# Key and query diagonals from one product per block, the query norm summed with the output norm

**Profile.** The page is one execution under the profiler, slowest core; times in us unless marked ns, Lnnn a source line. Parts: engine busy times, 40 slices in busy tenths (PEclk is TensorE's granted clock), DMA queues, the critical chain, the costliest instruction groups (busy, mean ns, idle before and its releaser), DMA issues. The chain is left out here.

```text
span 580.8 us, 26541 instructions; the slowest of 8 cores (563.8 to 580.8 us)
## 1 busy us (share of the span) xinstructions
PE 494.6 (85%) x11364; PEld 405.3 (70%) x11364; DVE 390.1 (67%) x1026; ACT 289.8 (50%) x703; POOL 234.3 (40%) x320
## 2 busy tenths in 40 slices
PE   4757989889897989898989897989899879858985
PEld 3646777677686767787878776878677767647763
DVE  1766868887586779687877895777778747132334
ACT  3642546864445466755464665555556444521110
POOL 3041553345354543364555542546355555200000
PEclk9876989999699999899999997999999989677878
DMA  7994011121212111212121111011100000000000
GB/s 174 285 273 112 2 48 41 29 68 30 65 31 76 30 58 29 67 31 67 31 76 32 58 29 58 29 59 31 58 13 21 5 21 3 2 1 2 0 0 19
DMA packets 23541, 30.02 MB, mean 52 GB/s; under 512 B 4672, under 2 KB 16000, under 8 KB 23424
## 3 DMA queue, kind: packets, MB, share of 16 engines
q1 hardware_dynamic: 23424, 28.31, 16.8%
HBM read 28.04 MB, written 0.26 MB: 49 GB/s over the span
## 5 line engine op out<-in xcount | busy, mean ns | idle before, releaser
L1312 POOL TENSOR_TENSOR ksuf<-ksuf,totals 128x256 f32<-128x256 f32 x96 | 69.6, 725 | 194.8 <-PE bank L423 194.8
L1026 DVE SCALAR_TENSOR_TENSOR conv<-bank,conv_all,conv 128x253 f32<-128x253 f32 (+2 forms) x288 | 124.7, 474 | 9.8 <-ACT conv L754 2.2
L369 PE MATMUL bank<-hT,w_qkv 128*128 128x256 f32 x384 | 106.1, 423 | 1.5 <-issue 1.2
L369 PEld LDWEIGHTS bank<-hT,w_qkv 128*128 128x128 f32 x384 | 75.9, 208 | 13.8 <-issue 1.6
L1073 DVE TENSOR_TENSOR kq<-kq,totals 128x512 f32<-128x512 f32 x96 | 73.5, 766 | 15.2 <-PE bank L423 15.1
L423 PE MATMUL bank<-kq,ksuf 128*32 128x32 f32 (+2 forms) x2944 | 69.6, 208 | 9.8 <-issue 7.5
L423 PEld LDWEIGHTS bank<-kq,ksuf 128*32 128x32 f32 (+1 forms) x2944 | 53.4, 118 | 29.0 <-issue 24.4
L754 ACT ACTIVATE conv<-bank,conv_all 128x256 f32<-128x256 f32 x96 | 40.3, 472 | 43.4 <-PE bank L369 43.0
L799 ACT ACTIVATE X_low<-bank 128x64 f32<-128x64 f32 x64 | 14.5, 226 | 65.7 <-PE bank L476 65.6
L476 PE MATMUL bank<-X_low,IP_low 32*32 32x16 f32 x2048 | 31.6, 182 | 14.9 <-issue 9.6
L1092 DVE COPY_PREDICATED low<-masks_low,bank 128x128 f32<-128x128 int32 x80 | 28.1, 351 | 21.8 <-PE bank L423 21.7
(11 more groups left out here) (156 smaller groups left out, 1000.9 us busy)
## 6 DMA issues: line engine op xcount, KB each, us to landing
w_qkv<-in_w_qkv SPq DMA_DIRECT2D x48, 256.0 KB, 3.8
w_o<-in_wo SPq DMA_DIRECT2D x16, 256.0 KB, 2.8
w<-in_w SPq DMA_DIRECT2D x3, 1024.0 KB, 10.6
g_b<-in_g_b SPq DMA_DIRECT2D x16, 128.0 KB, 2.2
f_b<-in_f_b SPq DMA_DIRECT2D x12, 128.0 KB, 3.9
gate_T<-in_gate SPq DMA_DIRECT2D x1, 704.0 KB, 12.2
up_T<-in_up SPq DMA_DIRECT2D x1, 704.0 KB, 11.9
down_T<-in_down SPq DMA_DIRECT2D x1, 640.0 KB, 11.7
```

The costliest lines, as they stand in the source:

```text
L369: mm = pe.matmul(PJ[i % 2][:, e * S:(e + 1) * S], w_qkv[:, s % 2, i, k, e * HD:(e + 1) * HD], hT[:, k, :], start=(k == 0), stop=(k == KD - 1))
L1026: op = dve.scalar_tensor_tensor(out=acc, in0=PJ[i % 2][:, e * S:(e + 1) * S - back], scalar=conv_all[:, i, head, TAPS - 1 - back:TAPS - ba ...
L1312: pool.tensor_tensor(view, view, right.unsqueeze(2).to_broadcast([P, right.shape[1], m]), ALU.mult).then_inc(ks_up, 1)
```

**Starting point.**

| | before |
|---|---|
| median of three runs (lowest to highest) | 580.2 us (579.79 to 582.11) |
| the profiled execution | 582.56 us, span 580.8 us |
| spans of the eight cores | 563.8 to 580.8 us |
| TensorE, matmuls: busy, number recorded | 494.6 us (85%), 11364 |
| TensorE, weight loads (beside the matmuls) | 405.3 us (70%), 11364 |
| VectorE | 390.1 us (67%) |
| ScalarE | 289.8 us (50%) |
| GpSimd | 234.3 us (40%) |

**Reference program.**

```python
q = _short_conv(h @ wq, conv_q).reshape(bsz, seq, H, HD)      # silu inside
k = _short_conv(h @ wk, conv_k).reshape(bsz, seq, H, HD)
...
def _l2norm(x, eps=1e-06):
    return x * jax.lax.rsqrt(jnp.sum(x * x, axis=-1, keepdims=True) + eps)
q = _l2norm(q) * scale                                        # scale = HD ** -0.5
k = _l2norm(k)
...
def step(St, inp):
    qt, kt, vt, gt, bt = inp
    St = St * jnp.exp(gt)[..., None]
    err = jnp.einsum('bhk,bhkv->bhv', kt, St)
    St = St + bt[..., None, None] * kt[..., None] * (vt - err)[..., None, :]
    return (St, jnp.einsum('bhk,bhkv->bhv', qt, St))
...
og = o * jax.nn.sigmoid(gate)
og = og * jax.lax.rsqrt(jnp.mean(og * og, axis=-1, keepdims=True) + EPS)
o = (og * onorm_w).reshape(bsz, seq, P)
x = x + o @ wo
```

**Change tried.** The activated k and q are now put in one tile `kr` of three planes: plane 1 holds q, planes 0 and 2 hold k of even and odd steps, so that k and q always lie side by side. `sums` makes one product per 32-column block, of k with the two planes (64 columns), and VectorE masks both diagonals with one instruction into `low` and adds up the one for k. The square of k is no longer formed. The square of q is formed by ScalarE into one of four buffers, scaled by a constant, and `z_sums` adds it on TensorE to the squares of the output, in the same accumulation; `sq_eps` is gone.

```diff
@@ -40,8 +41,9 @@
 IK = -(-INTER // P)
 LASTI = INTER - (IK - 1) * P
 BIG = 1e17
+Q_BUFFERS = 4
+Q_SCALE = 2 * HD * EPS ** 0.5
 GAP = 8
-QK = 2 * CH * GAP
...
@@ -121,7 +123,7 @@
     dt_all = sb("dt_all", [P, H])
     negA_all = sb("negA_all", [P, H])
     beta_all = sb("beta_all", [P, H, TILES])
-    low = sb("low", [P, LOW + 2, CH * BLK])
+    low = sb("low", [P, LOW + 4, CH * BLK])
...
     conv = sb("conv", [P, 3, COLS])
-    ksuf = sb("ksuf", [P, 2, COLS])
-    q_silu = sb("q_silu", [P, COLS])
+    kr = sb("kr", [P, 3, COLS])
     v_silu = sb("v_silu", [P, COLS])
     kq = sb("kq", [P, 4, 2, COLS])
-    prods = sb("prods", [P, 2, COLS])
+    q_sq = sb("q_sq", [P, Q_BUFFERS, COLS])
...
-    sq_eps = sb("sq_eps", [P, 4, CH])
...
@@ -376,19 +376,14 @@
                     pe.wait_ge(low_copied, 2)
                     pe.wait_ge(beta_tanh, 1)
                     pe.wait_ge(const_set, 3)
-                pe.wait_ge(squares_ready, s + 1)
+                pe.wait_ge(silu_ready[0], s + 1)
+                pe.wait_ge(silu_ready[1], s + 1)
                 need(pe, y_added, 2 * (s - 2))
                 for n in range(CH):
-                    for a in range(3):
-                        for b, rows in enumerate(blocks):
-                            if a < 2:
-                                c = GAP * (CH * a + n)
-                                mm = pe.matmul(MB[1][rows, c:c + GAP], block_cols(prods[:, a, :], n, b), ones[:, :],
-                                               start=True, stop=True)
-                            else:
-                                c = QK + n * BLK
-                                mm = pe.matmul(MB[1][rows, c:c + BLK], block_cols(ksuf[:, s % 2, :], n, b),
-                                               block_cols(q_silu, n, b), start=True, stop=True)
+                    for b, rows in enumerate(blocks):
+                        both = kr[:, s % 2:s % 2 + 2, n * P + b * BLK:n * P + (b + 1) * BLK]
+                        mm = pe.matmul(MB[1][rows, 2 * n * BLK:2 * (n + 1) * BLK], block_cols(kr[:, 2 * (s % 2), :], n, b), both,
+                                       start=True, stop=True)
                 mm.then_inc(sums_mm, 1)
...
@@ -556,11 +551,14 @@
             def z_sums(s):
 
                 pe.wait_ge(ssq_ready, s + 1)
+                pe.wait_ge(squares_ready, s + 1)
                 pe.wait_ge(k_ready, capped(s + 2))
                 for n in range(CH):
                     for b, rows in enumerate(blocks):
-                        mm = pe.matmul(MB[1][rows, n * GAP:(n + 1) * GAP], block_cols(z_sq, n, b), ones[:, :],
-                                       start=True, stop=True)
+                        pe.matmul(MB[1][rows, n * GAP:(n + 1) * GAP], block_cols(z_sq, n, b), ones[:, :],
+                                  start=True, stop=False)
+                        mm = pe.matmul(MB[1][rows, n * GAP:(n + 1) * GAP], block_cols(q_sq[:, s % Q_BUFFERS, :], n, b),
+                                       ones[:, :], start=False, stop=True)
                 mm.then_inc(ssq_mm, 1)
...
@@ -766,16 +764,14 @@
                     need(act, kq_init, s)
                 if i == 2:
                     need(act, v_turned, s)
-                dst = (ksuf[:, s % 2, :], q_silu[:, :], v_silu[:, :])[i]
+                dst = (kr[:, 2 * (s % 2), :], kr[:, 1, :], v_silu[:, :])[i]
                 act.activation(dst, conv[:, i, :], ACT.Silu).then_inc(silu_ready[i], 1)
 
             def squares(s):
 
-                act.wait_ge(silu_ready[0], s + 1)
                 act.wait_ge(silu_ready[1], s + 1)
-                need(act, sums_mm, s)
-                act.activation(prods[:, 0, :], ksuf[:, s % 2, :], ACT.Square)
-                act.activation(prods[:, 1, :], q_silu[:, :], ACT.Square).then_inc(squares_ready, 1)
+                need(act, ssq_mm, s - Q_BUFFERS + 1)
+                act.activation(q_sq[:, s % Q_BUFFERS, :], kr[:, 1, :], ACT.Square, scale=Q_SCALE).then_inc(squares_ready, 1)
...
                 need(act, o_mm, s - 3)
                 for b, rows in enumerate(blocks):
                     op = act.activation(BT[rows, s % 4, :].rearrange("p (n i) -> p n i", n=CH)[:, :, rows],
-                                        low[rows, LOW + s % 2, :].rearrange("p (n i) -> p n i", n=CH), ACT.Copy)
+                                        low[rows, LOW + 1 + s % 2, :].rearrange("p (n i) -> p n i", n=CH), ACT.Copy)
...
@@ -1037,13 +1033,15 @@
                 need(dve, rho_ready, s)
                 need(dve, x_init, s)
                 need(dve, bt_full, s - 1)
-                kk, qq = (MB[1][:, GAP * CH * a:GAP * CH * (a + 1)].rearrange("p (n g) -> p n g", g=GAP)[:, :, 0]
-                          for a in range(2))
-                qk = MB[1][:, QK:QK + CH * BLK].rearrange("p (n i) -> p n i", n=CH)
-                dve.tensor_scalar(sk[:, :], kk, EPS, None, ALU.add)
-                dve.tensor_scalar(sq_eps[:, s % 4, :], qq, EPS, 4 * HD * EPS, ALU.add, ALU.mult)
-                dve.tensor_tensor(low[:, LOW + s % 2, :].rearrange("p (n i) -> p n i", n=CH), qk,
-                                  eye_blocks[:, :].unsqueeze(1).to_broadcast([P, CH, BLK]), ALU.mult).then_inc(bt_init, 1)
+                both = MB[1][:, 0:2 * CH * BLK].rearrange("p (n a i) -> p n a i", n=CH, a=2)
+                first, kk = LOW + 2 * (s % 2), LOW + 3 * (s % 2)
+                dve.tensor_tensor(low[:, first:first + 2, :].rearrange("p a (n i) -> p n a i", n=CH), both,
+                                  eye_blocks[:, :].unsqueeze(1).unsqueeze(1).to_broadcast([P, CH, 2, BLK]), ALU.mult
+                                  ).then_inc(bt_init, 1)
+                dve.drain()
+                dve.tensor_reduce(sk[:, :], low[:, kk, :].rearrange("p (n i) -> p n i", n=CH), AX.X, ALU.add)
+                dve.drain()
+                dve.tensor_scalar(sk[:, :], sk[:, :], EPS, None, ALU.add)
                 dve.drain()
                 dve.reciprocal(rk[:, :], sk[:, :])
                 dve.drain()
...
-                out, mask = low[:, l:LOW + q + 1:LOW + q - l, :], masks_low[:, l, :]
+                out, mask = low[:, l:LOW + q + 2:LOW + 1 + q - l, :], masks_low[:, l, :]
...
@@ -1164,10 +1162,8 @@
 
                 dve.wait_ge(ssq_mm, s + 1)
                 need(dve, f_ready, s)
-                dve.scalar_tensor_tensor(out=f_arg[:, :],
-                                         in0=MB[1][:, 0:CH * GAP].rearrange("p (n g) -> p n g", g=GAP)[:, :, 0],
-                                         scalar=1.0 / HD, in1=sq_eps[:, s % 4, :], op0=ALU.mult, op1=ALU.add
-                                         ).then_inc(f_arg_ready, 1)
+                dve.tensor_scalar(f_arg[:, :], MB[1][:, 0:CH * GAP].rearrange("p (n g) -> p n g", g=GAP)[:, :, 0], 1.0 / HD,
+                                  4 * HD * EPS * EPS, ALU.mult, ALU.add).then_inc(f_arg_ready, 1)
...
@@ -1307,7 +1303,7 @@
                     pool.wait_ge(total_up, PRODUCT_LEVELS * s + l)
                 tot = total(s, l).rearrange("p (r two) -> p r two", two=2)
                 step = 2 if l == LEVELS - 1 else 1
-                view = ksuf[:, s % 2, :].rearrange("p (r two m) -> p r two m", two=2, m=m)[:, 0::step, 0, :]
+                view = kr[:, 2 * (s % 2), :].rearrange("p (r two m) -> p r two m", two=2, m=m)[:, 0::step, 0, :]
...
@@ -1371,6 +1367,7 @@
                 if back:
                     key_norms(b)
                     level(0, b)
+                if back:
                     level(1, b)
```

More of the change, by code:

```diff
@@ L18 @@
 ACT = mybir.ActivationFunctionType
+AX = mybir.AxisListType
 CORES = 8
@@ L422, in pairs_level @@
                         into = slice(0, HB) if l < LOW else slice(c // 2, (c + span) // 2)
-                        mm = pe.matmul(ab_view(l)[c:c + w, :, n, into], ksuf[:, s % 2, n * P + c:n * P + c + w],
+                        mm = pe.matmul(ab_view(l)[c:c + w, :, n, into], kr[:, 2 * (s % 2), n * P + c:n * P + c + w],
                                        rhs[:, :, :, 1, :], start=True, stop=True)
@@ L505, in turn_k @@
                 for b in range(2):
-                    mm = pe.transpose(MB[1][:, chunk(b)], ksuf[:, s % 2, chunk(2 * b)], ident[:, :])
+                    mm = pe.transpose(MB[1][:, chunk(b)], kr[:, 2 * (s % 2), chunk(2 * b)], ident[:, :])
                 mm.then_inc(k_turned, 1)
@@ L1320, in first_k @@
                 pool.wait_ge(silu_ready[0], s + 1)
-                pool.tensor_tensor(kq[:, s % 4, 0, :], ksuf[:, s % 2, :], decay_of(s), ALU.mult).then_inc(k_init, 1)
+                pool.tensor_tensor(kq[:, s % 4, 0, :], kr[:, 2 * (s % 2), :], decay_of(s), ALU.mult).then_inc(k_init, 1)
             def first_q(s):
@@ L1327, in first_q @@
                 pool.wait_ge(k_init, s + 1)
-                pool.tensor_tensor(kq[:, s % 4, 1, :], q_silu[:, :], decay_of(s), ALU.mult).then_inc(kq_init, 1)
+                pool.tensor_tensor(kq[:, s % 4, 1, :], kr[:, 1, :], decay_of(s), ALU.mult).then_inc(kq_init, 1)
             def output_norms(s):
```

**Predicted.** TensorE was taken to set the pace; -4 to +2 us from its sums and z, 1 to 3 us back from issue waits and 0.5 us gained at the start summed to about -3 us: 577.5 us, range 570 to 585.

**After the run.** Change in run time: +2.9%.

| | before | after |
|---|---|---|
| median (lowest to highest) | 580.96 us (579.79 to 582.11) | 597.15 us (595.51 to 601.14) |
| the profiled execution, its span | 582.56 us, 580.8 us | 595.95 us, 594.1 us |
| TensorE matmuls: busy, recorded | 494.6 us, 11364 | 494.9 us, 10852 |
| VectorE: busy, recorded | 390.1 us, 1026 | 412.1 us, 1026 |
| ScalarE busy | 289.8 us | 279.4 us |

The ratio after to before is 1.0286 (95% interval 1.0244 to 1.0328): 2.9% slower, some 16 us. TensorE lost 512 matmuls and is busy for as long as before. VectorE has as many instructions as before and is busy for 22 us more.

What follows compares the result with a forecast made beforehand.

Steps and rivals of the forecast that it cites:

- VectorE's longer norms lie off the path: Steady part: VectorE's longer norms, like ScalarE's saving, were said to lie off the path; no time was counted for them.
- The size of the norms: Norms on VectorE: a product of twice the width, a reduction and two drains more, charged only against the gain at the start.
- TensorE's own share: Sums and z on TensorE: 1.05 to 1.4 us a step against 1.3, -4 to +2 us over 16 steps.
- The rival named, 64-column products that cannot overlap: Sums on TensorE: 39 ns each, 1.2 us, a step 0.6 us more, time about 588 us; slower given 0.18.
- At the start the wait: TensorE's 8.3 us wait for the second square: two squares of about 0.6 us leave, longer VectorE chain takes part; 0.5 us gained.
- shorter "issue" waits of TensorE: TensorE's stream loses 64 of some 1,420 matmuls and loads per step, 4.5%; if issue waits shrink too, 1 to 3 us back.

**Why the prediction was wrong.**

The forecast was 577.5 us, within 570 to 585; the changed kernel took 597.15 us, 2.9% more than before (ratio 1.0286, 1.0244 to 1.0328).

The main cause of the loss: two four-element instructions in the norms on VectorE, the addition of EPS to the sum of squares of k and the product that gives `gamma`, run beside products of GpSimd and are held until these end. The first went from 0.15 to a mean of 0.43 us, the second from 0.18 to 0.95 us; the second took over 1 us in 14 of the 16 steps. With one wait added, so that GpSimd starts its product of k only behind the norms, the second took 0.16 us throughout, and the time fell from 1.0286 to 1.0103 of that of before: about two thirds of the loss.

- **The step that failed** was the sentence that VectorE's longer norms lie off the path. The prediction gave no reason for it; VectorE was busy for 67% of the span before, and idle time on the average is not slack at this place. Straight behind the norms VectorE multiplies keys and queries for the last level of the pairs (the products of keys with keys and queries), and then transposes the inverse that ScalarE spreads for the next product. TensorE waits for the first directly and for the second by way of ScalarE. After the change these waits are 8.4 and 13.0 us, in 14 steps each (mostly 0.47 and 0.95 us a step); before, they were 1.1 and 1.6 us in all. That is 18.7 us more. All waits of TensorE together rose by 13.2 us, from 77.1 to 90.3, as the span of the two profiled executions did (580.8 to 594.1 us).
- **The size of the norms was also missed.** They were thought longer by a wider product, a reduction and two drains. Undisturbed that is 1.52 us for 0.93 (as the run with the added wait showed); in the changed kernel they took 2.76 us. No term of the sum stood for what happens when VectorE and GpSimd read at the same time. The longer chain, put into the kernel before, cost 0.4% (0.05 to 0.75). In the changed kernel, with the hold-up gone, 1% was left (0.6 to 1.5). A run that also left out the reduction and the addition, whose output is then not the reference's, lay at 0.987 (0.978 to 0.997) of before, and on the four cores with like clocks in both kernels 0.5% under it. That points to the longer chain for the 1%; the exact size is open.
- **The two parts of the change meet.** Counted from the start of the gated output, GpSimd's product of k moved from 4.91 us to 4.15 us in the steps compared, and the end of the norms, undisturbed, from 4.34 to 4.93. In these steps the sums took TensorE 1.94 us up to the next line's start before (0.76 us of it in "issue", waiting for nothing shown) and 1.00 us after; that the shorter sums are what brought GpSimd forward is argued from this and not shown by a run of its own. With the sums split in two products again, and norms as short as before, the time was that of before (1.0000, 0.9965 to 1.0034). There GpSimd started as early in 6 of the 16 steps, in one at 4.13 us, and `gamma` had begun 0.03 us ahead of it.
- **What was right** is TensorE's own share. Where nothing interrupts them, the 32 matmuls of 64 columns took 0.58 us (forecast 0.35 to 0.7) and the 64 over z 0.75 us (forecast 0.7), together 1.33 us for 1.3 before. With the idle time in between, the two groups took 29.0 us over all 16 steps, for 30.2 before: near nothing, as said. The rival named, 64-column products that cannot overlap, did not occur: they take 18 ns each (0.58 us by 32), not 39. At the start the wait fell from 8.3 to 7.5 us, where 0.5 us was counted.
- **One term stays open.** The prediction counted 1 to 3 us back from shorter "issue" waits of TensorE. They fell by 10.1 us in the profiled executions, from 32.2 to 22.1, while the new waits came in; how much of this is a gain, and how much is only taken over by those waits, no run separates.

The Trainium skill, "SBUF — State Buffer", section "Who interferes with whom", says that GpSimd shares a second pair of SBUF ports with VectorE; that a VectorE instruction with two SBUF inputs contends with a GpSimd instruction that reads SBUF; that a `tensor_scalar` can take the pair as well; and that the one that comes second is blocked until the first is done. This case's traces agree: `gamma` reads `rk` and `beta_all` from SBUF and ended at 371.34 us, 0.01 us behind GpSimd's product; the addition of EPS, moved from a PSUM input to an SBUF one, ended 0.02 us behind another. The same page of the Trainium skill says that the order of issue decides who is blocked. Here too: in a step of before VectorE's product began 0.05 us ahead, and GpSimd's took 1.13 us in place of 0.62. The traces show who waits and for how long, and that the wait goes when the overlap goes; that the ports are the reason rests on that page of the Trainium skill.

**What to carry to other kernels.**

Idle time on the average says nothing about the place where a chain is made longer: look at which instructions come next on that engine and who waits for them, and whether GpSimd starts a product in just that stretch. A tiny instruction of VectorE can take nearly as long as the GpSimd product that it runs into (here 1.05 us beside 1.27), so count when each begins, not only how long each takes. Moving an input from PSUM to SBUF, or making the engine that triggers GpSimd faster, can change that meeting; one wait that holds the less urgent engine back can be worth more than it costs (here 1.8% of the time).

**What the hardware showed that was not expected.**

- A product of four elements a partition on VectorE took up to 1.055 us beside a GpSimd product of 1.27 us, and 0.16 us without it.
- Not every small instruction was held. In one step the reduction (`tensor_reduce`, one input, from SBUF) began 0.11 us behind a GpSimd product of 0.62 us and took its usual 0.28 us; in another the reciprocal began 0.10 us behind such a product and took its usual 0.18 us, while `gamma`, next, ended 0.02 us behind that product.
- 32 matmuls of 64 columns on 32-column tiles took 0.58 us where nothing interrupted them, 18 ns each, where 14 loads of 64-column weights took 0.54 us, 39 ns each: the wider moving side cost less than the wider weights.
- TensorE's shorter stream came out as no shorter busy time (494.9 us for 494.6, with 512 matmuls fewer).
